# A decoder layer on one core: softmax ahead of V's low part on VectorE, the bias on GpSimd, output weights split earlier, x in smaller first loads

## The chip, the core and the metric

One core of a Trainium2 chip runs the whole program. The metric is device microseconds (us) of one execution; lower is better. The kernel before took 1337.56 us, the median of 3 runs (1335.4 to 1338.81).

## The reference

A decoder layer in three parts over 32 sequences of 64 tokens, 512 channels, all in float32: grouped-query attention, cross-attention, and a feed-forward part with sign weights. The change lies in the first part:

```python
q = rope((x @ Wq) as 32 heads of 128)
k = rope((x @ Wk) as 8 groups of 128)
v = (x @ Wv) as 8 groups of 128
probs = softmax(where(causal, q @ k.T * D ** -0.5, -inf))
x = layernorm(x + (probs @ v) @ Wo + bo)
```

Each group of keys and values serves four query heads.

## The kernel before, in words

Every float32 product is made from a high part in a reduced format and a low part, the rest: `a_high*w_high + a_low*w_high + a_high*w_low`. So each operand is first copied (the high part) and then subtracted from its source (the low part). ScalarE copies high parts out of PSUM and VectorE subtracts to get the low ones (`low`, line 826); for the weights VectorE copies (lines 834, 840, 860) and GpSimd subtracts (lines 1185, 1190).

The attention part is a loop over 8 groups `g`, and in each over 4 chunks `c` of 512 tokens: 32 iterations `n`, written out for the first and the last group and rolled in a loop for the six between (`over_groups`). The order of the work is written out by hand in an `iteration` function for each engine, and semaphores are the only tie between the engines. In iteration `n` the pieces for chunk `n` and the rest of the chunk before, `m = n - 1`, are interleaved.

TensorE, in order: five projections of the rotated kind (one key tile, four query tiles; `project`, lines 331 to 333, 12 matmuls each) and the value projection; the transposes of the probabilities of `m` after the fourth; then `mix` of `m` (lines 355, 356), the transposes of V (line 422), the scores of `n` (line 379, 64 small matmuls, a signal after each half), and four output projections `out_project(m, 0..3)` (lines 365 to 367, 12 matmuls each). Projection `r` of these waits for `o_low(r)`, and for `r >= 2` also for `add(r - 2)`, as two PSUM banks take turns. The first projection of iteration `n + 1` waits for `v_low` of `n`, whose PSUM bank it takes.

VectorE, in order: the products with the cosine (`times_cos`, line 875); `turn_low` (the low part of the transposed probabilities); `mixed_low` 0 and 1 (the tiles `o_low`); the two halves of `v_low`, which wait for ScalarE's `v_high`; the value columns of the next group's weights in the last chunk of a group (line 834); `shift(n)`, six instructions, two halves each of mask add (885), row maximum (891) and subtraction (895); `add(m, 0)` and `mixed_low(m, 2)`, `add(m, 1)` and `mixed_low(m, 3)`; then sums (903), reciprocals (907) and normalisation (913); `add(m, 2)` and `add(m, 3)`. In the first group the output bias is added to the residual rows `resid` by VectorE (line 856), for chunk 0 between the fourth and fifth cosine product, for the others at the end of their iteration. In each first chunk of a group the output weights' high part `wo_high` is copied at the end of the iteration.

ScalarE, in order: the swapped halves for the rotation (`swapped`), `v_turn`, `o_high` 0 and 1, four instructions of `v_high`, `o_high` 2, two exponentials (line 657), `o_high` 3.

GpSimd, in order: for each of the five rotated tiles a product with the sine (line 1197) and the sum (line 1205); in the last chunk of a group the six low parts of the next group's weights (line 1185); in the first chunk `wo_low` (line 1190), which waits for `wo_high`.

SyncE issues the loads. At the start: constants, the key weights, all of chunk 0 of x, the rest of the first weights, the bias row, chunks 1 to 3 of x. Later loads wait for the buffer they refill; the cross-attention's weights wait until the bias has been added to all 16 tiles (`biased`), since the bias row shares their memory.

Of the kernel before, what the change touches and what calls it, by code (L numbers as in the profile page):

```python
# [29 lines left out]
ALU = mybir.AluOpType  # L30
ACT = mybir.ActivationFunctionType
AX_X = mybir.AxisListType.X
F32 = mybir.dt.float32
F32R = mybir.dt.float32r

P = 128
BANK = 512
B, T, C = 32, 64, 512
TOKENS = B * T
G, REP, D = 8, 4, 128  # L40
KT = C // P
CHUNK = 512
CHUNKS = TOKENS // CHUNK
PAIRS = CHUNK // P
TILES = TOKENS // P
GCOLS = (REP + 2) * D
# [21 lines left out]
def decoder_layer(nc, x, ctx, wqkv, wo, attn_bo, consts, x_wq, x_bq, x_wk, x_bk, x_wv, x_bv,  # L68
                  x_wo, x_bo, f_w, f_bias, f_gate, f_in, f_out, out):
    outer = ExitStack()  # L70
    with outer:
        def sem(name):
            return outer.enter_context(nc.semaphore(name))
# [85 lines left out]
        routing_turn = sb(two, "routing_turn", [PARTS, P], F32R)  # L159


        x_loaded = [sem(f"x_loaded{c}") for c in range(CHUNKS)]
        const_loaded, bo_loaded = sem("const_loaded"), sem("bo_loaded")
        wk_loaded, wqkv_loaded, wo_loaded = sem("wk_loaded"), sem("wqkv_loaded"), sem("wo_loaded")
        x_turned, x_high_done, x_low_done = sem("x_turned"), sem("x_high_done"), sem("x_low_done")
# [74 lines left out]
        def _(sp):  # L240
            sp.dma_start(const[:, :], consts).then_inc(const_loaded, 16)
            xt = x.rearrange("(i p) c -> p i c", p=P)

            sp.dma_start(stage[:, :, 0:D], wqkv[0, :, :, 0:D]).then_inc(wk_loaded, 16)
            for c in range(CHUNKS):
                sp.dma_start(resid[:, c * PAIRS:(c + 1) * PAIRS, :],
                             xt[:, c * PAIRS:(c + 1) * PAIRS, :]).then_inc(x_loaded[c], 16)
                if c == 0:
                    sp.dma_start(stage[:, :, D:GCOLS], wqkv[0, :, :, D:GCOLS]).then_inc(wqkv_loaded, 16)
                    sp.dma_start(bo_row, attn_bo.partition_broadcast(P)).then_inc(bo_loaded, 16)  # L250

            def load_wo(g):
                sp.wait_ge(w_low_done, PROJ_TILES * (g + 1))
# [56 lines left out]
        def _(pe):  # L310
# [2 lines left out]

            def turn_x(c):

                pe.wait_ge(x_loaded[c], 16)
                for t in range(c * PAIRS, (c + 1) * PAIRS):
                    if t >= 6:
                        pe.wait_ge(x_low_done, t - 5)
                    for k in range(KT):  # L320
                        last = nc.tensor.transpose(ps[:, 2 + t % 6, k * P:(k + 1) * P],
                                                   resid[:, t, k * P:(k + 1) * P], ident)
                    last.then_inc(x_turned, 1)
# [496 lines left out]
        def _(dve):  # L820
# [3 lines left out]
            def low(dst, src, high):  # L824

                return v.tensor_tensor(dst, src, high, ALU.subtract)  # L826

            def split_w_high(g, n, j):


                cols = slice(j * D, (j + 1) * D)
                dve.wait_ge(wqkv_loaded, 16 * g + 16)
                dve.wait_ge(projected, PROJ_TILES * n + j + 1)
                v.tensor_copy(w_high[:, :, cols], stage[:, :, cols]).then_inc(w_high_done, 1)
# [12 lines left out]
                        ps[:, 2 + t % 6, :].rearrange("p (k t) -> p k t", k=KT),  # L847
                        hi.bitcast(F32)).then_inc(x_low_done, 1)

            def add_bias(c):  # L850

                if c == 0:
                    dve.wait_ge(x_turned, TILES)
                    dve.wait_ge(bo_loaded, 16)
                for t in range(c * PAIRS, (c + 1) * PAIRS):
                    v.tensor_tensor(resid[:, t, :], resid[:, t, :], bo_row, ALU.add).then_inc(biased, 1)

            def split_first_w_high(j):
                cols = slice(j * D, (j + 1) * D)
                v.tensor_copy(w_high[:, :, cols], stage[:, :, cols]).then_inc(w_high_done, 1)  # L860
# [191 lines left out]
            def sign_tile(k):  # L1052
# [5 lines left out]
                dve.wait_ge(sign_step, 3 * k + 2)  # L1058
                v.tensor_tensor(sign_w[:, k, :], raw_w[:, k, :], below[:, :], ALU.subtract).then_inc(sign_step, 1)

            def iteration(n, g, c, first, last_group):
                m, mc = n - 1, (c - 1) % CHUNKS
                first_group = isinstance(g, int) and g == 0
                last_chunk = last_group and c == CHUNKS - 1
                last_of_group = c == CHUNKS - 1 and not last_group
                times_cos(n, c, 0)
                if first:
                    split_x_low(1)
                if last_of_group:
                    split_w_high(g + 1, n, 0)  # L1070
                times_cos(n, c, 1)
                if last_of_group:
                    split_w_high(g + 1, n, 1)
                for j in range(2, ROPE_TILES):
                    if first and j < CHUNKS:
                        split_x_low(j)
                    times_cos(n, c, j)
                    if last_of_group:
                        split_w_high(g + 1, n, j)
                    if first and j == REP - 1:  # L1080
                        add_bias(0)
                    if j == REP - 1 and not first:
                        turn_low(m)
                if not first:
                    mixed_low(m, 0)
                    mixed_low(m, 1)
                dve.wait_ge(v_high_done, n + 1)
                if first:
                    dve.wait_ge(zeroed, 1)
                for b in range(2):  # L1090
                    rows = slice(b * T, (b + 1) * T)
                    last = low(v_low[rows, :, b, :], ps[rows, BANK_PROJ, :].rearrange("p (r d) -> p r d", r=PAIRS),
                               v_high[rows, :, b, :].bitcast(F32))
                last.then_inc(v_low_done, 1)
                if last_of_group:
                    split_w_high(g + 1, n, REP + 1)
                if last_chunk:
                    dve.wait_ge(projected, ALL * PROJ_TILES)
                    first_stats(0)
                shift(n)  # L1100
                if not first:
                    if first_group:
                        dve.wait_ge(biased, n * PAIRS)
                    add(m, mc, 0)
                    mixed_low(m, 2)
                    add(m, mc, 1)
                    mixed_low(m, 3)
                sums(n)
                normalise_probs(n)
                if not first:  # L1110
                    if last_chunk:
                        dve.wait_ge(bias_loaded, BIASES)
                    add(m, mc, 2)
                    if last_chunk:
                        dve.wait_ge(small_loaded, SMALL)
                        sign_tile(0)
                    add(m, mc, 3)
                if first_group:
                    if c:
                        add_bias(c)  # L1120
                if c == 0:
                    split_wo_high(g, None if first else n)

            def finish(n):

# [53 lines left out]
        def _(pool):  # L1179
# [13 lines left out]
            def rotate(n, c, j, first):  # L1193
# [7 lines left out]
                if j == 0 and not first:  # L1201
# [3 lines left out]
                gp.tensor_tensor(dst, by_cos[:, slot, :].rearrange("p (b t) -> p b t", t=T), part,  # L1205
                                 ALU.add).then_inc(rotated, 1)

            for j in range(PROJ_TILES):
                split_w_low(0, j)

            def iteration(n, g, c, first, last_group):
                rotate(n, c, 0, first)
                for j in range(1, ROPE_TILES):
                    rotate(n, c, j, first)
                if c == CHUNKS - 1 and not last_group:
                    for j in range(PROJ_TILES):
                        split_w_low(g + 1, j)
                if c == 0:
                    split_wo_low(g)

            over_groups(pool, iteration, lambda n: None)


# [126 lines left out]
```

## Time and profile before

| | |
|---|---|
| median of 3 runs | 1337.56 us (1335.4 to 1338.81) |
| the profiled execution | 1334.24 us, of which the span of the trace is 1332.5 us |
| TensorE busy | 1224.7 us (92%) |
| VectorE, ScalarE, GpSimd busy | 830.7, 568.1, 638.2 us |
| mean granted TensorE clock | 0.973 of full speed |
| attention part | the first some 1146 us; the rest is cross-attention and feed-forward |

PE is TensorE's matmuls, PEld its weight loads, DVE is VectorE, ACT ScalarE, POOL GpSimd, SP SyncE. In a row of the timeline stand the start and the duration in us, the engine, the line of the kernel, the operation with output and inputs, and how many such instructions in a row; in brackets the idle time of the engine just before and what ended it. TensorE's matmuls are pipelined, so that a row's duration is longer than its distance to the next.

### The profile page before, as it was taken

What the parts mean: (1) busy time and instruction counts of PE and PEld (TensorE: products, weight loads), DVE (VectorE), ACT (ScalarE), POOL (GpSimd) and SP (SyncE); (2) the same over time, 40 slices, a digit from 0 to 9 for tenths busy, and PEclk for the clock granted to TensorE, in tenths of its full rate; (3) what the DMA queues carried; (4) which work ended last, traced back from release to release, by engine and by line L of the source; (5) the groups of instructions that cost most, each with busy time, mean ns of one, the idle gap of its engine ahead of it and who ended that gap; (6) DMA issues with size and microseconds to landing.
All of it is one profiled execution on the core that took longest, in us unless ns stands there. A gap on an engine that the chain in (4) does not pass through costs nothing.

```text
span 1332.5 us, 25962 instructions
## 1 busy us (share of the span) xinstructions
PE 1224.7 (92%) x9952; PEld 1015.2 (76%) x9952; DVE 830.7 (62%) x1413; ACT 568.1 (43%) x994; POOL 638.2 (48%) x610
## 2 busy tenths in 40 slices
PE   7799999999999999999999999999999998788875
PEld 6688788878887888778887788788878887666664
DVE  6567655665556555645564656555665556789983
ACT  4344334434444444444444444334434445245552
POOL 5533644354435353635354533544354433367774
PEclk9899999999999999999999999999999999989996
DMA  6100110000100010001000100010000002001110
GB/s 218 50 1 1 37 48 1 1 33 1 48 1 33 1 48 1 32 1 48 0 1 33 48 1 1 33 48 1 0 32 1 0 1 68 26 27 65 51 40 34
DMA packets 12879, 37.26 MB, mean 28 GB/s; under 512 B 2736, under 2 KB 3376, under 8 KB 10848
## 3 DMA queue, kind: packets, MB, share of 16 engines
q1 hardware_dynamic: 12768, 35.61, 7.7%
q8 instruction: 91, 1.49, 0.5%
q14 instruction: 20, 0.16, 0.0%
HBM read 31.41 MB, written 4.19 MB: 27 GB/s over the span
## 4 chain that ended last, share of the span: by engine, by line
PE 62%; DVE 20%; issue 8%; ACT 6%; POOL 3%; DMA 0%; DVEq 0%; SPq 0%; ACTq 0%; POOLq 0%
PE ps L332 13%; PE ps L331 13%; PE ps L333 13%; PE ps L365 5%; ACT v_high L636 5%; PE ps L367 5%; PE ps L366 5%; DVE prob L885 3%; DVE row_max L891 3%; PE ps L355 2%; PE ps L356 2%; PE ps L342 2%; DVE v_low L826 2%; DVE prob L895 2%; DVE o_low L826 2%
## 5 line engine op out<-in xcount | busy, mean ns | idle before, releaser
L1197 POOL TENSOR_TENSOR swapped<-swapped,const 128x512 f32<-128x512 f32 x160 | 207.2, 1295 | 433.8 <-ACT swapped L636 431.2
L636 ACT ACTIVATE swapped<-ps 64x512 f32<-64x512 f32 x320 | 189.9, 593 | 436.4 <-PE ps L333 396.8
L331 PE MATMUL ps<-x_high,w_high 128*128 128x512 f32 x768 | 302.7, 394 | 5.6 <-DVE by_cos L875 4.1
L332 PE MATMUL ps<-x_low,w_high 128*128 128x512 f32 x768 | 299.6, 390 | 2.5 <-issue 2.3
L333 PE MATMUL ps<-x_high,w_low 128*128 128x512 f32 x768 | 299.9, 390 | 0.0
L875 DVE TENSOR_TENSOR by_cos<-ps,const 128x512 f32<-128x512 f32 x160 | 110.6, 692 | 271.3 <-ACT swapped L636 204.5
L365 PE MATMUL ps<-wo_high,o_high 128*128 128x512 f32 x512 | 210.8, 412 | 40.4 <-DVE o_low L826 40.4
L367 PE MATMUL ps<-wo_high,o_low 128*128 128x512 f32 x512 | 203.6, 398 | 0.0
L366 PE MATMUL ps<-wo_low,o_high 128*128 128x512 f32 x512 | 203.5, 397 | 0.0
L1205 POOL TENSOR_TENSOR q_rot<-by_cos,swapped 128x512 f32<-128x512 f32 x128 | 167.0, 1305 | 13.5 <-DVE by_cos L875 4.1
L331 PEld LDWEIGHTS ps<-x_high,w_high 128*128 128x128 f32 x768 | 144.7, 188 | 35.7 <-DVE by_cos L875 4.8
L333 PEld LDWEIGHTS ps<-x_high,w_low 128*128 128x128 f32 x768 | 144.4, 188 | 33.4 <-issue 3.5
L332 PEld LDWEIGHTS ps<-x_low,w_high 128*128 128x128 f32 x768 | 144.7, 188 | 28.9
L365 PEld LDWEIGHTS ps<-wo_high,o_high 128*128 128x128 f32 x512 | 98.4, 192 | 75.0 <-DVE o_low L826 53.5
L939 DVE TENSOR_TENSOR resid<-ps,resid 128x512 f32<-128x512 f32 x128 | 87.8, 686 | 53.7 <-PE ps L367 53.7
L367 PEld LDWEIGHTS ps<-wo_high,o_low 128*128 128x128 f32 x512 | 98.3, 192 | 21.9
L366 PEld LDWEIGHTS ps<-wo_low,o_high 128*128 128x128 f32 x512 | 98.6, 193 | 18.9
L636 ACT ACTIVATE o_high<-ps 128x512 fp32r<-128x512 f32 x128 | 72.5, 593 | 80.4 <-PE ps L367 80.1
L826 DVE TENSOR_TENSOR o_low<-ps,o_high 128x512 fp32r<-128x512 f32 x128 | 84.9, 684 | 34.3 <-ACT o_high L636 34.3
L1190 POOL TENSOR_TENSOR wo_low<-stage,wo_high 128x2048 fp32r<-128x2048 f32 x8 | 36.9, 4609 | 133.7 <-DVE wo_high L840 133.7
L826 DVE TENSOR_TENSOR pt<-ps,pt 64x512 fp32r<-64x512 f32 x128 | 88.2, 689 | 15.9 <-ACT pt L636 13.8
L826 DVE TENSOR_TENSOR v_low<-ps,v_high 64x512 fp32r<-64x512 f32 x64 | 44.1, 689 | 77.7 <-ACT v_high L636 77.3
(106 smaller groups left out, 1786.1 us busy)
## 6 DMA issues: line engine op xcount, KB each, us to landing
stage<-in_wqkv SPq DMA_DIRECT2D x7, 1536.0 KB, 6.8
stage<-in_wo SPq DMA_DIRECT2D x8, 1024.0 KB, 4.9
resid<-in_x SPq DMA_DIRECT2D x4, 1024.0 KB, 12.6
ctx_t<-in_ctx SPq DMA_DIRECT2D x16, 256.0 KB, 3.0
out<-final SPq DMA_DIRECT2D x16, 256.0 KB, 2.4
stage<-in_wqkv SPq DMA_DIRECT2D x1, 1280.0 KB, 8.5
raw_w<-in_f_w SPq DMA_DIRECT2D x1, 1024.0 KB
stage<-in_wqkv SPq DMA_DIRECT2D x1, 256.0 KB, 3.4
```

The costliest lines, as they stand in the source:

```text
L331: mm(acc, w_high[:, k, cols], x_high[:, k, tok], start=(k == 0), stop=False)
L332: mm(acc, w_high[:, k, cols], x_low[:, k, tok], start=False, stop=False)
L333: last = mm(acc, w_low[:, k, cols], x_high[:, k, tok], start=False, stop=(k == KT - 1))
L365: mm(acc, o_high[:, r % 2, h, :], wo_high[:, h, :], start=(h == 0), stop=False)
L366: mm(acc, o_high[:, r % 2, h, :], wo_low[:, h, :], start=False, stop=False)
L367: last = mm(acc, o_low[:, r % 2, h, :], wo_high[:, h, :], start=False, stop=(h == REP - 1))
L636: return nc.scalar.activation(dst, src, ACT.Copy)
L826: return v.tensor_tensor(dst, src, high, ALU.subtract)
L875: v.tensor_tensor(by_cos[:, slot, :].rearrange("p (b t) -> p b t", t=T), ps[:, bank, :].rearrange("p (b t) -> p b t", t=T), cos.unsqueeze( ...
L939: v.tensor_tensor(tile, ps[:, BANK_ACC + r % 2, :], tile, ALU.add).then_inc(resid_added, 1)
L1197: gp.tensor_tensor(part, part, sin.unsqueeze(1).to_broadcast([P, 8, T]), ALU.mult)\
L1205: gp.tensor_tensor(dst, by_cos[:, slot, :].rearrange("p (b t) -> p b t", t=T), part, ALU.add).then_inc(rotated, 1)
```

## The change

Four edits. On VectorE, `shift(n)`, `add(m, 0)` and `mixed_low(m, 2)` come ahead of `v_low` (now `values_low`), and the value columns of the next group's weights behind `mixed_low(m, 3)`. The bias is added by GpSimd, at the end of each iteration of the first group. The first `wo_high` is copied where VectorE added the bias for chunk 0. Chunk 0 of x comes in four loads of one tile each, the first of them ahead of the key weights, TensorE waits for each tile by itself, and the bias row is loaded last.

```diff
         @block.sync
-            sp.dma_start(stage[:, :, 0:D], wqkv[0, :, :, 0:D]).then_inc(wk_loaded, 16)
-            for c in range(CHUNKS):
+            for t in range(PAIRS):
+                sp.dma_start(resid[:, t, :], xt[:, t, :]).then_inc(x_tile_loaded[t], 16)
+                if t == 0:
+                    sp.dma_start(stage[:, :, 0:D], wqkv[0, :, :, 0:D]).then_inc(wk_loaded, 16)
+            sp.dma_start(stage[:, :, D:GCOLS], wqkv[0, :, :, D:GCOLS]).then_inc(wqkv_loaded, 16)
+            for c in range(1, CHUNKS):
                 sp.dma_start(resid[:, c * PAIRS:(c + 1) * PAIRS, :],
                              xt[:, c * PAIRS:(c + 1) * PAIRS, :]).then_inc(x_loaded[c], 16)
-                if c == 0:
-                    sp.dma_start(stage[:, :, D:GCOLS], wqkv[0, :, :, D:GCOLS]).then_inc(wqkv_loaded, 16)
-                    sp.dma_start(bo_row, attn_bo.partition_broadcast(P)).then_inc(bo_loaded, 16)
+            sp.dma_start(bo_row, attn_bo.partition_broadcast(P)).then_inc(bo_loaded, 16)
...
         @block.tensor
             def turn_x(c):
-                pe.wait_ge(x_loaded[c], 16)
+                if c:
+                    pe.wait_ge(x_loaded[c], 16)
                 for t in range(c * PAIRS, (c + 1) * PAIRS):
+                    if c == 0:
+                        pe.wait_ge(x_tile_loaded[t], 16)
...
         @block.vector
             def iteration(n, g, c, first, last_group):
...
                     if first and j == REP - 1:
-                        add_bias(0)
+                        split_wo_high(0, None)
...
                 if not first:
                     mixed_low(m, 0)
                     mixed_low(m, 1)
-                dve.wait_ge(v_high_done, n + 1)
-                if first:
-                    dve.wait_ge(zeroed, 1)
-                for b in range(2):
...
-                last.then_inc(v_low_done, 1)
-                if last_of_group:
-                    split_w_high(g + 1, n, REP + 1)
                 if last_chunk:
                     dve.wait_ge(projected, ALL * PROJ_TILES)
                     first_stats(0)
                 shift(n)
                 if not first:
                     if first_group:
                         dve.wait_ge(biased, n * PAIRS)
                     add(m, mc, 0)
                     mixed_low(m, 2)
+                values_low(n, first)
+                if not first:
                     add(m, mc, 1)
                     mixed_low(m, 3)
+                if last_of_group:
+                    split_w_high(g + 1, n, REP + 1)
                 sums(n)
                 normalise_probs(n)
...
-                if first_group:
-                    if c:
-                        add_bias(c)
-                if c == 0:
-                    split_wo_high(g, None if first else n)
+                if c == 0 and not first:
+                    split_wo_high(g, n)
...
         @block.gpsimd
+            def add_bias(c):
+                if c == 0:
+                    pool.wait_ge(x_turned, TILES)
+                    pool.wait_ge(bo_loaded, 16)
+                for t in range(c * PAIRS, (c + 1) * PAIRS):
+                    gp.tensor_tensor(resid[:, t, :], resid[:, t, :], bo_row, ALU.add).then_inc(biased, 1)
...
                 if c == 0:
                     split_wo_low(g)
+                if isinstance(g, int) and g == 0:
+                    add_bias(c)
```

`values_low` holds the lines taken out of VectorE's iteration, unchanged.

## Rows read from the trace of the kernel before

**Rows 1.** The page's chain that ended last, shares by engine.

```profile
PE 62%; DVE 20%; issue 8%; ACT 6%; POOL 3%; DMA 0%; DVEq 0%; SPq 0%; ACTq 0%; POOLq 0%
```

**Rows 2.** Waits of TensorE: who waited for whom, us in total, times, longest.

```profile
PE ps L365 <- DVE o_low L826: 40.4, 31, 2.1
```

**Rows 3.** Timeline of TensorE in an iteration in mid-run, scores and output projections.

```profile
379.62 2.09 PE L379 MATMUL ps<-k_rot,q_rot 128*64 128x64 f32 x64
...
386.99 0.39 PE L367 MATMUL ps<-wo_high,o_low 128*128 128x512 f32 x1
388.60 0.50 PE L365 MATMUL ps<-wo_high,o_high 128*128 128x512 f32 x1 [1.22 <-DVE o_low L826]
```

**Rows 4.** Timeline of VectorE in the same iteration.

```profile
382.25 1.39 DVE L826 TENSOR_TENSOR v_low<-ps,v_high 64x512 fp32r<-64x512 f32 x2 [2.39 <-ACT v_high L636]
383.67 1.29 DVE L885 TENSOR_TENSOR prob<-ps,const 128x512 f32<-128x512 f32 x2
...
387.26 0.68 DVE L939 TENSOR_TENSOR resid<-ps,resid 128x512 f32<-128x512 f32 x1
387.86 0.68 DVE L826 TENSOR_TENSOR o_low<-ps,o_high 128x512 fp32r<-128x512 f32 x1
```

**Rows 5.** Timeline of ScalarE in the same iteration.

```profile
384.75 0.60 ACT L636 ACTIVATE o_high<-ps 128x512 fp32r<-128x512 f32 x1 [2.54 <-PE ps L367]
...
387.91 0.58 ACT L636 ACTIVATE o_high<-ps 128x512 fp32r<-128x512 f32 x1
```

**Rows 6.** Timeline of TensorE, last chunk of a group (the next iteration).

```profile
413.83 2.08 PE L379 MATMUL ps<-k_rot,q_rot 128*64 128x64 f32 x64
...
423.45 0.50 PE L365 MATMUL ps<-wo_high,o_high 128*128 128x512 f32 x1 [1.87 <-DVE o_low L826]
```

**Rows 7.** Timeline of GpSimd, the same iteration.

```profile
413.19 7.71 POOL L1185 TENSOR_TENSOR w_low<-stage,w_high 128x512 fp32r<-128x512 f32 x6
```

**Rows 8.** Timeline of VectorE, bias adds of chunk 0 and chunk 1.

```profile
31.34 5.26 DVE L856 TENSOR_TENSOR resid<-resid,blocks 128x512 f32<-128x512 f32 x4
...
83.72 2.49 DVE L856 TENSOR_TENSOR resid<-resid,blocks 128x512 f32<-128x512 f32 x4
```

**Rows 9.** Busy time in stretches of 5 us; granted clock, DMA share, GB/s stand last.

```profile
60.00:65.00 5.00, 5.00 (x18) 4.00 (x17) 3.74 (x6) 4.16 (x8) 4.64 (x5) 0.73 0.07 11
...
420.00:425.00 5.00, 3.13 (x13) 2.25 (x13) 5.00 (x9) 1.72 (x3) 0.90 (x1) 0.95 0.52 193
425.00:430.00 5.00, 5.00 (x18) 3.96 (x17) 2.91 (x7) 0.00 (x0) 0.00 (x0) 0.71 0.06 23
...
1120.00:1125.00 5.00, 4.96 (x15) 3.92 (x16) 4.05 (x9) 0.88 (x1) 0.00 (x0) 0.66 0.00 0
```

**Rows 10.** Timeline of TensorE, start of the run and iterations 0 and 1.

```profile
7.87 3.65 PE L321 MATMUL ps<-const,resid 128*128 128x128 f32 x16 [7.87 <-DMA resid<-in_x]
...
38.76 3.64 PE L379 MATMUL ps<-k_rot,q_rot 128*64 128x64 f32 x64 [0.84 <-POOL q_rot L1205]
...
50.12 0.50 PE L331 MATMUL ps<-x_high,w_high 128*128 128x512 f32 x1 [2.07 <-DVE by_cos L875]
...
58.82 0.50 PE L331 MATMUL ps<-x_high,w_high 128*128 128x512 f32 x1 [2.08 <-DVE by_cos L875]
```

**Rows 11.** Timeline of VectorE, iteration 0.

```profile
40.39 1.39 DVE L826 TENSOR_TENSOR v_low<-ps,v_high 64x512 fp32r<-64x512 f32 x2 [3.19 <-ACT v_high L636]
...
48.25 1.22 DVE L840 CAST wo_high<-stage 128x2048 fp32r<-128x2048 f32 x1
```

**Rows 12.** Timeline of GpSimd, iteration 0.

```profile
33.73 1.73 POOL L1197 TENSOR_TENSOR swapped<-swapped,const 128x512 f32<-128x512 f32 x1
...
49.55 4.61 POOL L1190 TENSOR_TENSOR wo_low<-stage,wo_high 128x2048 fp32r<-128x2048 f32 x1 [10.94 <-DVE wo_high L840]
```

**Rows 13.** Timeline of SyncE, the first load of output weights.

```profile
20.28 0.34 SPq L254 DMA_DIRECT2D stage<-in_wo  x1
```

**Rows 14.** The page's DMA issues: count, KB each, median us to landing.

```profile
stage<-in_wo SPq DMA_DIRECT2D x8, 1024.0 KB, 4.9
```

More of the change, by code:

```diff
@@ L159, in decoder_layer @@
         routing_turn = sb(two, "routing_turn", [PARTS, P], F32R)
-        x_loaded = [sem(f"x_loaded{c}") for c in range(CHUNKS)]
+        x_loaded = {c: sem(f"x_loaded{c}") for c in range(1, CHUNKS)}
+        x_tile_loaded = [sem(f"x_tile_loaded{t}") for t in range(PAIRS)]
         const_loaded, bo_loaded = sem("const_loaded"), sem("bo_loaded")
@@ L848, in split_x_low @@
                         hi.bitcast(F32)).then_inc(x_low_done, 1)
-            def add_bias(c):
-                if c == 0:
[L853 to L856, printed above, removed]
             def split_first_w_high(j):
@@ L1059, in sign_tile, with values_low @@
                 v.tensor_tensor(sign_w[:, k, :], raw_w[:, k, :], below[:, :], ALU.subtract).then_inc(sign_step, 1)
+            def values_low(n, first):
+                dve.wait_ge(v_high_done, n + 1)
+                if first:
+                    dve.wait_ge(zeroed, 1)
+                for b in range(2):
+                    rows = slice(b * T, (b + 1) * T)
+                    last = low(v_low[rows, :, b, :], ps[rows, BANK_PROJ, :].rearrange("p (r d) -> p r d", r=PAIRS),
+                               v_high[rows, :, b, :].bitcast(F32))
+                last.then_inc(v_low_done, 1)
             def iteration(n, g, c, first, last_group):
@@ L1086, in iteration @@
                     mixed_low(m, 1)
-                dve.wait_ge(v_high_done, n + 1)
-                if first:
-                    dve.wait_ge(zeroed, 1)
-                for b in range(2):
-                    rows = slice(b * T, (b + 1) * T)
-                    last = low(v_low[rows, :, b, :], ps[rows, BANK_PROJ, :].rearrange("p (r d) -> p r d", r=PAIRS),
-                               v_high[rows, :, b, :].bitcast(F32))
-                last.then_inc(v_low_done, 1)
-                if last_of_group:
-                    split_w_high(g + 1, n, REP + 1)
                 if last_chunk:
@@ L1117, in iteration @@
                     add(m, mc, 3)
-                if first_group:
-                    if c:
-                        add_bias(c)
-                if c == 0:
-                    split_wo_high(g, None if first else n)
+                if c == 0 and not first:
+                    split_wo_high(g, n)
             def finish(n):
```

## The prediction

> **What bounds the kernel now.** I read the chain of waits first. TensorE holds 62% of it and VectorE 20%, [rows 1], though by the table TensorE is busy for 92% of the span: a busy engine that must still stop for another one. Who stops it stands in the list of TensorE's waits: one line carries nearly all of the attention part, 31 waits of `out_project` for `o_low`, 40.4 us in total and 1.3 on average, one in each iteration that has a chunk behind it [rows 2]. The timeline of one iteration shows the place. TensorE ends `out_project(m, 1)` at about 387.2 and stands still for 1.22 us, until `o_low(2)` is written at 388.54 [rows 3, 4]. And VectorE, which writes it, had stood still for 2.39 us for ScalarE's `v_high` just before `v_low` [rows 4], with the softmax of the same iteration queued behind it. Its scores start at 379.62 and take 2.09 [rows 3], so they were there by 381.7. The bound is thus an order on VectorE, not its load.
>
> **Softmax ahead of V's low part.** The six instructions of `shift` took from 383.67 to 387.26, 0.60 each [rows 4]. In the new order the first half can start at 380.8 (half of the scores), the second mask add at 381.8, and five instructions from there end at 384.8. `add(m, 0)` needs `out_project(m, 0)`, which had ended when ScalarE began `o_high` 2 at 384.75; `o_low(2)` needs that tile, done at 385.35 [rows 5]. So the add runs 384.9 to 385.5 and `o_low(2)` to 386.1. TensorE asks for it at 387.2: 1.0 us to spare, and the wait is gone.
>
> What is late next? `v_low` (1.4) now lies between `o_low(2)` and `add(m, 1)`: it ends at 387.5, the add at 388.1. ScalarE's `o_high` 3, which began at 387.91 behind the exponentials [rows 5], has those ahead of it some 1.4 earlier and waits only for `out_project(m, 1)`: done at 388.1. `o_low(3)` ends at 388.8. TensorE wants it after `out_project(m, 2)`; two of these took from 381.7 to 387.2 [rows 3], 2.75 each, so at 389.95, with 1.2 to spare. `v_low` at 387.5 is needed by the next projection, at 392.7. Nothing else in the iteration moves relative to TensorE, and in the last chunk of all `first_stats` fits into the time in which VectorE waited.
>
> **The last chunk of a group** is tighter: GpSimd makes `w_low` from 413.19 on, and five of the six tiles (the sixth now comes later) last to 419.6 at 1.29 each [rows 7]. The scores start at 413.83 [rows 6], so the subtractions, 4.0 behind them by the count above, begin at 417.8, beside GpSimd. These read two tiles in SBUF. What that does is shown by the bias adds, also with two such operands: 1.31 each beside GpSimd, 0.62 alone [rows 8]. So the two subtractions take 1.4 longer, 0.4 more than there is to spare; I take a wait of 0.5 in these 7 iterations, 3.5 in all (bounds: 0, if they slip through, and 11, the second rival). The trace of before never shows this overlap for the subtractions, since they ran when GpSimd was done.
>
> The Trainium skill (SBUF — State Buffer, section "SBUF: two separate sides") speaks against the change here: GpSimd and a VectorE instruction with two SBUF inputs take the port pair that they share as an exclusive lock for a whole instruction. By it each subtraction may wait a full GpSimd instruction, and the sum would be that of the second rival; the rows on the bias adds agree that they block each other.
>
> So this part gives 40.4 - 3.5 = 36.9.
>
> **The clock.** After some waits the granted clock fell to the lower of its two levels, 1.2 GHz: after the 1.87 us at 423.45 [rows 6] the stretches read 0.95 and 0.71 of full speed [rows 9], which costs 5 x (0.05 + 0.29) = 1.7 us. I find this at five of the seven ends of a group, where the wait is 1.8 to 1.9; never after the waits of 1.2 or less; and once more at the last chunk of all, 5 x 0.34 = 1.7 [rows 9]. If the long waits go, six dips go: 10.2. Bounds: 0, if they stay, and 10.2.
>
> **The start.** Three edits together, counted from TensorE's first transposes, which waited until 7.87 for all of chunk 0; 16 of them then took 3.65 [rows 10]. With four loads three quarters of that, 2.7, lie ahead of the last tile's landing, as the same bytes are loaded ahead of it. But chunk 1 of x is behind the same bytes as before, less the bias row, and TensorE will ask for it earlier: between 0 and 2.7, I take 2.0. SyncE issues three DMAs more, all ahead of work that has to wait for bytes anyway.
>
> The bias for chunk 0 left VectorE 5.26 us late for the fifth cosine product [rows 8]; a copy of 1.22 [rows 11] takes its place. The last sum `q_rot`, for which the scores at 38.76 had waited [rows 10], then follows its sine product, which ended at 35.46 [rows 12], and with 1.3 of its own ends at 36.8: 1.9 earlier. The copy waits for a load that is issued behind GpSimd's first six `w_low`, before at 20.28 [rows 13], and takes 4.9 [rows 14]: landed by 25.2 at the latest, while the copy is due at 31.34 less the 2.0 of above. The wait costs nothing; with 4 us less to spare the fifth product, queued behind the copy, would pay for it.
>
> Against this, the first softmax now runs ahead of `v_low`, on which the next projection waits (it ended at 41.78 [rows 11]). Scores from 34.9, at the full clock 2.1 long; five instructions to 40.0; 1.4 more beside `wo_low`, which GpSimd now makes here; `v_low` to 42.8, 1.0 later in spite of the 3.9 gained, and the projection with it.
>
> Then the real gain: `wo_low` (4.61) no longer stands ahead of iteration 1's rotation [rows 12], so the two waits for the cosine go, 2.07 + 2.08 [rows 10], and the dip after them, 5 x 0.27 = 1.35 [rows 9]: 5.5. GpSimd goes from the last sum (34.8 with the 2.0) to `wo_low` (39.4) and the bias adds, four at 1.3 to 1.7 (46.2 at the latest); the first sine product is due some 4 behind 42.8, when a projection of 2.75 and a swap are done. TensorE's longer rest ahead of that projection may bring a dip of its own, about 1.5. Sum: 5.5 - 1.0 - 1.5 = 3.0, between 0 and 7.
>
> The other bias adds (2.49 at the end of an iteration [rows 8]) delayed nobody on VectorE, and GpSimd stands idle from its last sum to the next rotation; the subtractions may meet the last of the four there, 0.7, within the 1.0 to spare: nothing either way. The cross-attention's weights are loaded behind `biased`, hundreds of microseconds ahead of their use. `split_w_high` of the value columns moves back behind `mixed_low(m, 3)`, and GpSimd's sixth `w_low` with it; the projection that needs it is the last of six in the next iteration.
>
> **Sum.** 36.9 + 10.2 + 3.0 = 50.1 off the profiled 1334.24: 1284.1. The median of before lies 3.3 above that execution; dips that come in five of seven places or in seven would make just such a difference, and they go, so I add nothing: **1284**.
>
> **Rivals.**
>
> *The dips stay.* The clock falls for a reason other than the long waits. For it: two equal waits had no dip. Against: none is found after short ones. 1284 + 10 = 1294.
>
> *GpSimd blocks VectorE at the seven ends of a group.* Each subtraction waits a whole `w_low`, 2 x 1.29 = 2.6, less 1.0 to spare: 1.6 instead of 0.5, 7.7 more; a wait of that length sits close to those that had a dip, and five of them add 8.5. 1292 to 1300, say 1298. For it: how the bias adds lengthened [rows 8]; against: only 1.4 more for two there.
>
> *The start gives it back.* Chunk 1 lands as late as before, and `v_low` behind the blocked softmax costs 3 us more: 1284 + 6 = 1290.
>
> *The wait moves (slower).* `v_low` now stands ahead of `o_low(3)`. If ScalarE's `o_high` 3 or `add(m, 1)` came so late that TensorE stopped ahead of `out_project(m, 3)` in all 31 iterations, it would begin to cost when `o_low(3)` is 1.2 later than counted and make the kernel slower from 1.6 more (50.1 / 31). At 2.1 per iteration, the longest such wait now [rows 2], it is 65 us against 50: 1349, without any dips. Against: both spare times above.
>
> *The change does not reach the wait*, because `o_low(2)` hangs on `o_high` 2 and not on VectorE: excluded by its end at 385.35, 1.8 before TensorE asks [rows 5].
>
> **Chances.** Forecast 0.65 (own range 1276 to 1290), dips stay 0.10, blocking 0.14, start 0.05, no change 0.03, slower 0.03. A difference of 0.3%, 4 us, is about what a measurement can tell: faster 0.94, same 0.03, slower 0.03. The range takes in the first three rivals, and below the forecast the bounds without blocking (3.5) and with a start of 7 (4), and a little for the tail: 1273 to 1300.
>
> **What would show it.** The line of waits for `o_low` falls from 40.4 to under 5, all of it in last chunks of a group; VectorE's `shift` starts about 1.2 behind the scores' start; subtractions of about 1.3 each beside `w_low`; granted clock 1.00 between 100 and 1090; no wait for the cosine in iteration 1. It is wrong if TensorE waits ahead of `out_project(m, 3)`, or if the clock dips where no wait stands.

## The result, and the profile after

The changed kernel takes 1306.53 us (median of 4 runs, 1304.03 to 1306.95), the kernel before in the same session 1337.17: a ratio of 0.9767 [0.975, 0.9785]. The forecast was 1284 with a range of 1273 to 1300. The sign was right; the time lies 22 us above the forecast and outside the range.

The wait that the change was aimed at is gone. In the list of TensorE's waits of the kernel after (waiting line, releaser, us in total, times, longest) no line of its matmuls for `o_low` is left of the 40.4 us of [rows 2]; its weight loads keep one of 3.9 us in 7, at the ends of the groups. New at the head of the list is a wait for nothing that the profile shows, `issue`:

```profile
PE ps L338 <- issue: 15.2, 5, 3.4
...
PE ps L337 <- DVE v_low L832: 5.9, 1, 5.9
PE ps L337 <- issue: 5.4, 5, 1.3
PE ps L385 <- POOL q_rot L1204: 2.5, 7, 0.7
```

Five times in each line: that is how often the rolled loop of the six middle groups turns back to its head. The kernel before has the same line, small enough to be passed over:

```profile
PE ps L332 <- issue: 2.3, 4, 0.7
```

The page's chain of waits says the same for the kernel after: VectorE's share fell from 20% to 9%, that of `issue` rose from 8% to 16% [rows 1]. GpSimd's rose too, from 3% to 12%, but in the attention part TensorE's own waits for it come to only 2.5 us.

```profile
PE 60%; issue 16%; POOL 12%; DVE 9%; ACT 2%; DMA 0%; POOLq 0%; SPq 0%; DVEq 0%; ACTq 0%
```

The timeline of VectorE in the iteration that answers to [rows 3, 4] (its scores start at 369.55) shows the new order:

```profile
370.75 0.69 DVE L883 TENSOR_TENSOR prob<-ps,const 128x512 f32<-128x512 f32 x1 [0.97 <-PE ps L385]
...
373.47 1.28 DVE L893 TENSOR_TENSOR prob<-prob,row_max 128x512 f32<-128x512 f32 x2
374.68 0.69 DVE L937 TENSOR_TENSOR resid<-ps,resid 128x512 f32<-128x512 f32 x1
375.31 0.69 DVE L832 TENSOR_TENSOR o_low<-ps,o_high 128x512 fp32r<-128x512 f32 x1
375.92 1.38 DVE L832 TENSOR_TENSOR v_low<-ps,v_high 64x512 fp32r<-64x512 f32 x2
377.34 0.69 DVE L937 TENSOR_TENSOR resid<-ps,resid 128x512 f32<-128x512 f32 x1
378.03 0.69 DVE L832 TENSOR_TENSOR o_low<-ps,o_high 128x512 fp32r<-128x512 f32 x1
```

The first mask add starts 1.2 behind the scores' start, `o_low(2)` is done at 376.0, 6.4 behind it (the prediction: 6.5), `o_low(3)` at 378.7, 9.2 behind it (predicted 9.2), and TensorE waits for neither.

The last chunk of a group, the timelines of GpSimd and VectorE, where the subtractions run beside GpSimd's `w_low`:

```profile
405.33 1.29 POOL L1184 TENSOR_TENSOR w_low<-stage,w_high 128x512 fp32r<-128x512 f32 x1
406.59 1.74 POOL L1184 TENSOR_TENSOR w_low<-stage,w_high 128x512 fp32r<-128x512 f32 x1
...
406.16 1.01 DVE L893 TENSOR_TENSOR prob<-prob,row_max 128x512 f32<-128x512 f32 x1
407.10 1.78 DVE L893 TENSOR_TENSOR prob<-prob,row_max 128x512 f32<-128x512 f32 x1
408.80 0.68 DVE L937 TENSOR_TENSOR resid<-ps,resid 128x512 f32<-128x512 f32 x1
409.40 0.68 DVE L832 TENSOR_TENSOR o_low<-ps,o_high 128x512 fp32r<-128x512 f32 x1
```

They take 2.71 together, 1.35 each on average against 0.64 alone, as forecast from [rows 8]. The average hides how: each subtraction ends 0.55 behind the `w_low` beside it (406.62 and 407.17, 408.33 and 408.88), and the `w_low` that began during the first subtraction took 1.74, where the four before it took 1.27 to 1.29. It is so at all seven ends of a group. The Trainium skill (SBUF — State Buffer, section "SBUF: two separate sides") has the two engines exclude each other for whole instructions where VectorE reads two inputs from SBUF and GpSimd reads SBUF too; these rows agree with that.

Then the turn of the loop itself, TensorE's timeline. The last output projection of the group ends, and the next instruction is the first one of the loop's body:

```profile
415.47 0.39 PE L373 MATMUL ps<-wo_high,o_low 128*128 128x512 f32 x1
416.96 0.49 PE L337 MATMUL ps<-x_high,w_high 128*128 128x512 f32 x1 [1.10 <-issue]
...
417.76 0.40 PE L337 MATMUL ps<-x_high,w_high 128*128 128x512 f32 x1
421.23 0.59 PE L338 MATMUL ps<-x_low,w_high 128*128 128x512 f32 x1 [3.08 <-issue]
421.61 0.63 PE L339 MATMUL ps<-x_high,w_low 128*128 128x512 f32 x1
...
424.17 0.62 PE L339 MATMUL ps<-x_high,w_low 128*128 128x512 f32 x1
424.60 0.43 PE L337 MATMUL ps<-x_high,w_high 128*128 128x512 f32 x1
```

TensorE stands still for 1.10 and then, four matmuls later, for 3.08, though no semaphore is missing; the matmuls behind it come every 0.43 us instead of every 0.23, so at the lower of the clock's two levels (1.2 GHz). At the same place of the kernel before stood one wait of 0.55. What else happened there is seen on SyncE's queue and in the busy times by 1 us (PE, weight loads, VectorE, ScalarE, GpSimd, then granted clock, DMA share, GB/s):

```profile
414.56 0.33 SPq L257 DMA_DIRECT2D stage<-in_wo  x1
```

```profile
416.00:417.00 1.00, 0.04 (x1) 0.04 (x1) 0.85 (x2) 0.00 (x0) 0.00 (x0) 1.00 0.64 254
417.00:418.00 1.00, 1.00 (x4) 0.81 (x5) 0.00 (x0) 0.00 (x0) 0.00 (x0) 1.00 1.02 434
418.00:419.00 1.00, 0.15 (x1) 0.00 (x0) 0.00 (x0) 0.00 (x0) 0.00 (x0) 1.00 0.75 303
419.00:420.00 1.00, 0.00 (x0) 0.00 (x0) 0.00 (x0) 0.00 (x0) 0.00 (x0) 1.00 0.00 0
...
422.00:423.00 1.00, 1.00 (x4) 0.76 (x3) 0.00 (x0) 0.00 (x0) 0.00 (x0) 0.50 0.00 0
```

The next group's output weights (1 MB) are loaded across the turn. This load waits for the sixth `w_low`, the one of the value columns, whose copy on VectorE the change put behind `mixed_low(m, 3)`. In the kernel before, the load was issued at 421.07 and the turn came at 430.6: it had landed.

Where the time went in the two profiled executions is counted by the starts of the scores, which cut the span without gaps. The last column is the prediction's own sum, divided by the same cuts:

| stretch | before, us | after, us | gained | predicted |
|---|---|---|---|---|
| start to the scores of iteration 1 | 68.45 | 66.66 | 1.8 | 3.0 |
| 25 iterations that hold no turn | 855.94 | 820.40 | 35.5 | 27.9 |
| 5 iterations over a turn | 185.80 | 199.71 | -13.9 | 15.3 |
| from the scores of iteration 31 on | 222.31 | 218.03 | 4.3 | 3.8 |
| span | 1332.5 | 1304.8 | 27.7 | 50.0 |

Of the 22.3 missing, the turns lack 29.2 and the start 1.2; the ordinary iterations and the tail gave 8.1 more.

### The profile page after: what moved, and what is told of

It is laid out like the page before. It is cut to its first block, busy times and chain, and to the rows that moved or that the text cites. A ratio compares the mean times of both kernels' runs of the same rounds, so it can differ in the third digit from the quotient of the medians.

```text
span 1304.8 us, 25965 instructions
## 1 busy us (share of the span) xinstructions
PE 1221.5 (94%) x9952; PEld 1018.8 (78%) x9952; DVE 836.5 (64%) x1397; ACT 566.3 (43%) x994; POOL 661.8 (51%) x626
## 3 DMA queue, kind: packets, MB, share of 16 engines
q8 instruction: 91, 1.49, 0.5%
## 4 chain that ended last, share of the span: by engine, by line
PE 60%; issue 16%; POOL 12%; DVE 9%; ACT 2%; DMA 0%; POOLq 0%; SPq 0%; DVEq 0%; ACTq 0%
PE ps L337 10%; PE ps L338 10%; PE ps L339 10%; PE ps L371 7%; PE ps L373 6%; PE ps L372 6%; PE ps L385 4%; POOL swapped L1196 4%; POOL q_rot L1204 3%; POOL wo_low L1189 2%; PE ps L348 1%; PE ps L361 1%; PE ps L362 1%; DVE stats L942 1%; ACT pt L642 1%
## 5 line engine op out<-in xcount | busy, mean ns | idle before, releaser
L337 PE MATMUL ps<-x_high,w_high 128*128 128x512 f32 x768 | 308.3, 401 | 12.7 <-DVE v_low L832 5.9
L338 PE MATMUL ps<-x_low,w_high 128*128 128x512 f32 x768 | 305.2, 397 | 15.2 <-issue 15.2
L339 PE MATMUL ps<-x_high,w_low 128*128 128x512 f32 x768 | 305.2, 397 | 0.0
L371 PE MATMUL ps<-wo_high,o_high 128*128 128x512 f32 x512 | 204.0, 398 | 0.9
L373 PE MATMUL ps<-wo_high,o_low 128*128 128x512 f32 x512 | 199.5, 390 | 0.0
L372 PE MATMUL ps<-wo_low,o_high 128*128 128x512 f32 x512 | 199.4, 389 | 0.0
L339 PEld LDWEIGHTS ps<-x_high,w_low 128*128 128x128 f32 x768 | 147.8, 192 | 47.4 <-issue 16.2
L337 PEld LDWEIGHTS ps<-x_high,w_high 128*128 128x128 f32 x768 | 148.1, 193 | 45.5 <-issue 7.5
L338 PEld LDWEIGHTS ps<-x_low,w_high 128*128 128x128 f32 x768 | 147.8, 192 | 30.0
L373 PEld LDWEIGHTS ps<-wo_high,o_low 128*128 128x128 f32 x512 | 96.1, 188 | 20.6
L642 ACT ACTIVATE v_high<-ps 64x512 fp32r<-64x512 f32 x128 | 75.7, 592 | 26.3 <-PE ps L428 25.2
```

The costliest lines, as they stand in the source:

```text
L337: mm(acc, w_high[:, k, cols], x_high[:, k, tok], start=(k == 0), stop=False)
L338: mm(acc, w_high[:, k, cols], x_low[:, k, tok], start=False, stop=False)
L339: last = mm(acc, w_low[:, k, cols], x_high[:, k, tok], start=False, stop=(k == KT - 1))
L371: mm(acc, o_high[:, r % 2, h, :], wo_high[:, h, :], start=(h == 0), stop=False)
L372: mm(acc, o_high[:, r % 2, h, :], wo_low[:, h, :], start=False, stop=False)
L373: last = mm(acc, o_low[:, r % 2, h, :], wo_high[:, h, :], start=False, stop=(h == REP - 1))
```

## The experiments

Two accounts of the turns stood against each other. *Theory A:* TensorE's instructions for the loop's head must be fetched when the loop turns, and the fetch waits behind the load of output weights, which the change moved there. *Theory B:* the fetch itself takes that long; in the kernel before, TensorE's stop for `o_low` and the low clock behind it let the fetch run ahead, and without a stop it shows. Ratios are to the kernel before, timed beside each; the last two columns are of one profiled execution each.

| run | us | ratio | `issue` waits at turns, us | five distances over a turn, us |
|---|---|---|---|---|
| kernel after | 1306.53 | 0.9767 [0.975, 0.9785] | 20.6 | 199.7 |
| a1_load_after_turn | 1297.73 | 0.9707 [0.9675, 0.9739] | 13.4 | 187.2 |
| a2_load_earlier | 1299.98 | 0.9724 [0.969, 0.9757] | 14.3 | 191.2 |
| a3_no_loop | 1274.52 | 0.9533 [0.9501, 0.9564] | 0 | 165.3 |
| b1_before_load_at_turn | 1355.08 | 1.0121 [1.0082, 1.016] | 16.0 | 204.2 |
| c1_stop_before_turn | 1303.16 | 0.9749 [0.9722, 0.9776] | 4.5 | 186.2 |
| b2_before_no_loop | 1325.13 | 0.9909 [0.988, 0.9938] | 0 | 177.3 |
| d3_softmax_order_alone | 1307.84 | 0.9785 [0.9755, 0.9816] | 20.2 | 198.5 |
| d1_one_load_of_chunk_0 | 1307.67 | 0.9777 [0.9751, 0.9803] | 20.8 | 199.4 |
| e1_no_loop_v_low_first_once | 1271.43 | 0.951 [0.9495, 0.9525] | 0 | not counted |
| a3_no_loop_again | 1271.7 | 0.9505 [0.9492, 0.9518] | 0 | not counted |

**Is it the loop at all?** The kernel after, with the six groups written out for the compute engines (SyncE's own loop stays rolled):

```diff
-            with eng.Fori(1, G - 1) as g:
+            for g in range(1, G - 1):
```

> The changed kernel with the six middle groups written out for the compute engines in place of the rolled loop, so that nothing turns; the loads stay where the change puts them. Both theories: the ten waits and the low clock after them go, 1306 - 34 = 1272 us. If the load holds up the fetch of instructions in a straight stream as well, waits of 1 us and more stay at the ends of the groups, 7 places instead of 5.

1274.52 us, 32 less than the kernel after. The waits for `issue` at the turns are gone, and the list begins with the parts behind the attention:

```profile
PE ps L560 <- DVE routing L1032: 14.4, 14, 2.1
```

The load is issued at 407.22, 1.2 ahead of the group's end as in the kernel after, and now disturbs nobody. TensorE's timeline passes from one group to the next at full rate:

```profile
408.14 0.39 PE L373 MATMUL ps<-wo_high,o_low 128*128 128x512 f32 x1
408.37 0.39 PE L337 MATMUL ps<-x_high,w_high 128*128 128x512 f32 x1
```

So the whole 34.4 us by which the five distances exceed this run's (199.7 - 165.3) hang on the turn. They are the waits and the low clock behind them: over the 20 us from each turn on, the mean granted clock of the kernel after was 0.83, 0.91, 0.83, 0.91 and 0.83, a loss of 13.8 us, and 20.6 + 13.8 = 34.4. The Trainium skill (Runtime: NRT & Kernel Launch, section "Instruction fetch mechanics") says that a taken branch to a target outside the fetched window makes the engine wait for a DMA fetch of its instructions; the waits that stand only where the loop turns, and go with it, agree.

**Is it the load?** In the kernel after, the load held back until three projections of the next group are done:

```diff
             def load_wo(g):
                 sp.wait_ge(w_low_done, PROJ_TILES * (g + 1))
+                if not isinstance(g, int) or g >= 1:
+                    sp.wait_ge(projected, PROJ_TILES * CHUNKS * g + 3)
```

> The changed kernel, with the load of the output weights issued only when the third projection of the new group is done, so that no big load is in flight when the rolled loop of groups turns. Theory A (TensorE's next instructions have to be fetched at the turn, and the fetch waits behind the 1 MB load that the change has moved to just that moment): the two waits per turn (1.1 and 3.0 us, five turns) fall to 0.7 or less, the low clock after them goes, the distance of the scores over a turn falls from 39.4 to 40.5 to some 33.6, the kernel takes 1276 us. Theory B (the fetch at the turn shows because TensorE no longer stops ahead of it; the load has no part in it): unchanged, 1306, waits of 1.1 and 3.0.

1297.73: by the medians the load explains about 9 of the 32, by the five distances 12.5 of the 34.4 (199.7 - 187.2; in its profile the stretch from the scores of iteration 31 on is 2.8 us longer than in the kernel after). The waits shrink and do not go, with no load in flight. TensorE's timeline at the same turn:

```profile
413.94 0.39 PE L375 MATMUL ps<-wo_high,o_low 128*128 128x512 f32 x1
414.94 0.49 PE L339 MATMUL ps<-x_high,w_high 128*128 128x512 f32 x1 [0.61 <-issue]
...
417.83 0.39 PE L340 MATMUL ps<-x_low,w_high 128*128 128x512 f32 x1 [1.71 <-issue]
```

The busy times by 1 us show a small transfer around it, 16 GB/s for 1 us, so 16 KB:

```profile
412.00:413.00 1.00, 1.00 (x6) 0.84 (x5) 1.00 (x5) 0.00 (x0) 0.86 (x1) 1.00 0.06 16
...
415.00:416.00 1.00, 1.00 (x4) 0.79 (x5) 0.31 (x1) 0.00 (x0) 0.00 (x0) 1.00 0.07 16
```

That is the size of a packet on the page's instruction queue (91 packets, 1.49 MB; 80 in a3, where nothing turns). The trace's records of DMA packets show them as two packets of that queue, 412.35 to 413.34 and 415.44 to 416.53. Two such packets stand at each of the 40 turns in the eight profiles with a rolled loop, and every one of the 62 waits for `issue` there ends 1.2 to 1.8 us after one of them does. With no load in flight (before, a1, a2, c1) the second starts 2.0 to 2.6 us after the end of the first. With the load across the turn (after, b1, d1, d3) it is 3.4 to 4.8, and the start falls within 0.4 us of the end of the load's data: in the kernel after, at 418.85 and 419.03. So the waits are for instructions, and the load delays the second packet. What the packets hold is not recorded.

The other way round, the load put onto the turn of the kernel before, nothing else changed:

```diff
             def load_wo(g):
                 sp.wait_ge(w_low_done, PROJ_TILES * (g + 1))
+                if not isinstance(g, int) or g >= 1:
+                    sp.wait_ge(out_projected, PAIRS * CHUNKS * g - 5)
```

> The kernel before, its order untouched, with the load of the output weights held back until the third output projection of a group's last chunk is done, so that it is in flight when the loop turns. Theory A: the wait of 0.5 to 0.7 us at each of the five turns grows to 3 or 4, and the kernel is slower by 5 x 3 = 15 us or more, 1352. Theory B: unchanged, 1337.

1355.08: 16.6 us slower than the kernel before, measured beside it (1355.08 - 1338.5). Its list of TensorE's waits:

```profile
PE ps L367 <- DVE o_low L828: 39.9, 31, 2.1
PE ps L334 <- issue: 16.0, 5, 3.4
```

`o_low` is as before, and `issue` rises from 2.3 to 16.0. Both directions thus show that a load across the turn lengthens the fetch, but in the kernel after this is the smaller part.

In a2 the value columns were copied ahead of `shift` instead, so that the load goes out earlier, at 409.25:

```diff
+                if last_of_group:
+                    split_w_high(g + 1, n, REP + 1)
                 shift(n)
...
-                if last_of_group:
-                    split_w_high(g + 1, n, REP + 1)
```

> The changed kernel, with the copy of the value columns of the next group's weights back ahead of the softmax (in VectorE's wait for the scores), so that GpSimd's sixth low part and the load behind it come some 4 us earlier and the load ends about where the loop turns. Theory A: waits at the turns fall from 20.6 us in total to under 8, 1280 to 1295 us. Theory B: unchanged, 1306.

1299.98, and 14.3 us of `issue` waits are left, where Theory A wanted under 8: nearly what holding the load back gave. It pays with a wait of about 0.3 for `o_low` in the last chunks of a group.

**What hid the fetch before?** a1, and in the last chunk of a group alone the old order of VectorE, so that TensorE stops there again:

```diff
+                if last_of_group:
+                    values_low(n, first)
+                    split_w_high(g + 1, n, REP + 1)
...
                 shift(n)
...
-                values_low(n, first)
+                if not last_of_group:
+                    values_low(n, first)
```

> a1_load_after_turn (no load in flight at a turn), with the old order of VectorE in the last chunk of a group alone, so that TensorE again stops for 1.9 us ahead of the third output projection there, one projection pair ahead of the turn. Theory B (the fetch behind the turn takes a fixed time from when TensorE's front end reaches the branch, and a stop of the array ahead of the turn hides it): the ten waits at the turns fall from 13.4 us to under 4, seven waits for o_low of 1.9 us come back, and the time stays near a1's, 1298 +- 6. Rival (a fixed wait per turn, whatever stood ahead of it): 13.4 us of waits stay, the stops come on top, 1311 or more.

1303.16, and the waits for `issue` fall from 13.4 to 4.5, close to the forecast of under 4. Six of the seven stops are 1.87 to 1.88 us, the one in group 0 is 3.96. TensorE's timeline, the stop and the turn 7 us behind it, and the turn before this one:

```profile
415.21 0.50 PE L373 MATMUL ps<-wo_high,o_high 128*128 128x512 f32 x1 [1.87 <-DVE o_low L834]
415.55 0.40 PE L374 MATMUL ps<-wo_low,o_high 128*128 128x512 f32 x1
...
422.23 0.39 PE L375 MATMUL ps<-wo_high,o_low 128*128 128x512 f32 x1
422.46 0.39 PE L339 MATMUL ps<-x_high,w_high 128*128 128x512 f32 x1
```

```profile
286.81 0.49 PE L340 MATMUL ps<-x_low,w_high 128*128 128x512 f32 x1 [1.90 <-issue]
```

At the turn of 422 nothing waits, and so at one more of the five; at the other three one wait is left where a1 has two: 1.90, 1.71 and 0.92. What differs is the stretch behind the stop. Where the clock fell there, the first of the two packets starts 3.6 to 4.4 us ahead of TensorE's last matmul before the turn, and the waits are 0, 0 and 0.92; where it did not fall, 2.7 ahead, and 1.90 and 1.71 are left. In a1 it is 1.6, in the kernel before 3.8 to 4.3. So B holds for what a1 left: a stop, and the slow stretch behind it, keep TensorE back while the fetch goes on, and the further back it is kept, the more of the fetch is hidden. It is no gain: the five distances are the same within 1 us (186.2 against 187.2), as the stop costs what the fetch did, and the kernel pays for it also in groups 0 and 6, where no turn follows.

**Is the low clock the loop's?** The kernel before with its groups written out (the edit of a3):

> The kernel before, with the six middle groups written out for the compute engines. The five turns cost it 11.6 us by the distances of the scores (37.2 against 34.85 where a group ends without a turn): waits of 0.5 to 0.7 and a stretch at the low clock at each. If the low clock there comes from the stop of 1.9 us (as the prediction had it), it stays and only the waits go: 1334. If it belongs to the loop, all of it goes: 1326. Against a3_no_loop this gives what the change is worth without turns.

1325.13. The stops for `o_low` are all there (39.5 us in 31), but of the seven stops of 1.8 at a group's end only two are now followed by a low clock (five of seven in the kernel before): two distances of 36.43 against 34.79 to 34.83. The time is that of the forecast's second case, but the low clock did not go whole. A stop of that length brings it at some places and not at others, in either kernel; what decides is open. The same run gives a check on the working of the prediction: from b2 to a3, without turns on either side, the change is worth 1325.13 - 1274.52 = 50.6 us, and the prediction's sum was 50.1. That they meet is luck: the five iterations at the group ends gave 12.0 of the 15.3 predicted (177.3 - 165.3), and the 25 others 35.3 instead of 27.9.

**Which edit carries the gain?** The kernel before with the new order on VectorE alone (`values_low` and the value columns behind the softmax, as in the change's diff, the other three edits left out):

> The kernel before with nothing but the new order on VectorE (softmax, first add and third low tile ahead of V's low part; value columns behind). If the order carries the result: the 31 waits for o_low are gone, the waits at the turns are there (20 us), and the other three edits are worth what the prediction gave them for the start, about 3: 1309.5; if the start is worth less than it seemed, 1307. If the waits at the turns came from the bias on GpSimd or the loads of x, they would be absent here: 1275.

1307.84 against 1306.53 of all four: the order carries 29.3 of 30.6 us, and the rest is within the intervals. Its `issue` waits are those of the kernel after, so the turn's cost comes with the order too. And the kernel after with one load for chunk 0 of x:

```diff
-            for t in range(PAIRS):
-                sp.dma_start(resid[:, t, :], xt[:, t, :]).then_inc(x_tile_loaded[t], 16)
...
+            sp.dma_start(resid[:, 0:PAIRS, :], xt[:, 0:PAIRS, :]).then_inc(x_tile_loaded[0], 16)
```

> The changed kernel with chunk 0 of x in one load again, behind the key weights. If the four loads are worth the 2.0 us of the prediction: 1308.5. If the first projection, earlier but at the lower clock, and chunk 1 of x, landing when it did before, have eaten the gain (the trace of the changed kernel has the first projection 2.1 us earlier and its end only 0.15): no difference, 1306.5 +- 1, and the scores of iteration 0 start at 36.9 +- 0.3 as in the changed kernel.

1307.67, 1.1 more than the kernel after: not to be told from it. In its profile the scores of iteration 0 start at 38.89, 2.0 later than in the kernel after and against the second forecast; its first projection ran at the low clock, as in the kernel after.

**Can the start's new wait be had back?** In a3, `v_low` of iteration 0 alone put ahead of `shift`:

```diff
+                if first:
+                    values_low(n, first)
...
-                values_low(n, first)
                 if not first:
+                    values_low(n, first)
```

> a3_no_loop with V's low part ahead of the softmax in iteration 0 alone, where TensorE has nothing else to do than to wait for it (5.8 us in the changed kernel). Theory: the wait of 5.8 us falls to 1 or 2, but VectorE's softmax then delays the first cosine product of iteration 1 by some 3, on which the third projection waits: 2 us gained, 0.998 of a3 or less. Rival: the delay of the cosine takes all of it, the same time as a3.

> The same kernel as a3_no_loop, beside the one above on the same chip: 1274 +- 2, no wait of TensorE between the scores of iteration 1 and those of 31.

1271.43 against 1271.70: no difference, as the rival had it. The wait moves, as TensorE's timeline shows:

```profile
40.32 0.50 PE L337 MATMUL ps<-x_high,w_high 128*128 128x512 f32 x1 [1.12 <-DVE v_low L832]
...
50.32 0.79 PE L337 MATMUL ps<-x_high,w_high 128*128 128x512 f32 x1 [4.26 <-DVE by_cos L873]
```

What the first projection no longer waits for, the third waits for. The fastest kernel of the study is a3, written out: 0.9505 [0.9492, 0.9518] of the kernel before (medians of 5 and 9 runs).

## Why the prediction missed

**The wait for `o_low`: right.** It went but for a remnant, for the reason given. `v_low` between `o_low(2)` and `add(m, 1)` made nobody wait, and the rival in which the wait moves to `o_low(3)` did not come. In the last chunks the subtractions took what was forecast (1.35 each on average), so that the rival with a whole `w_low` ahead of each was too dear. Of the 0.5 of waiting that followed, 0.3 came: TensorE's row shows no wait, but the matmul that needs `o_low(2)`, which ended at 410.1, starts 0.53 behind the one ahead of it instead of 0.23.

```profile
409.60 0.39 PE L373 MATMUL ps<-wo_high,o_low 128*128 128x512 f32 x1
410.13 0.50 PE L371 MATMUL ps<-wo_high,o_high 128*128 128x512 f32 x1
```

Over seven such places 2.0 us were lost, where 3.5 had been counted.

**The size per iteration: too small.** The distance of two scores fell from 34.24 on average to 32.82 in the 25 iterations, 1.42, where the waits in them sum to 28.93, 1.16 each. A wait's row gives only TensorE's idle time between modelled ends; the matmul before it also takes its full 0.39 instead of the 0.23 to the next start, and the first one behind it takes longer to the next as well (0.34, 388.60 to 388.94 behind the wait of [rows 3]). The two make 0.27 and are got back too. About 7 us more than predicted.

**The turn of the loop: the step that failed.** The prediction said "Nothing else in the iteration moves relative to TensorE", and counted the five low clocks at the group ends as gained. But one thing keeps its own time, whatever TensorE does: the fetch of TensorE's instructions at the turn. With the stop of 1.87 gone [rows 6], TensorE is at the branch earlier than its instructions are. And the load, whose chain the prediction followed only to its user ("the last of six in the next iteration"), stood in the fetch's way. The `issue` waits of 2.3 us in the kernel before were the sign: the turn was already paying, with the stop as cover. The price: 34.4 us over five turns, 20.6 of it waits and 13.8 the low clock behind them. By a1's distances the load is 12.5 us of it; by c1 and a3 the rest is the fetch and its clock.

**The dips: a wait stood ahead of each, but they did not go.** The rule "the clock falls after long waits" stood in so far as each dip of the kernel after between 100 and 1090 us followed one: the turn made five pairs of new ones. That a long wait brings a dip did not stand: in b2 it was so at two of seven. The rival "the dips stay" had the outcome at these five places and another reason, and it was priced at 10 us without the waits themselves. No rival held the mechanism; the two rivals that were nearest in time (1294 and 1298) came out there by other ways. Between 100 and 1090 us the clock dips after the turns and nowhere else; written out (a3), only in its last chunk of all.

**The start: 1.8 instead of 3.0.** TensorE began its transposes at 4.12 instead of 7.87 and the first projection at 10.84 instead of 12.93, but that projection ran at half rate, a matmul every 0.43 us up to 14.84 (read from the starts, as the records of the clock begin at 15.04), and ended 0.15 earlier than before:

```profile
10.84 0.80 PE L337 MATMUL ps<-x_high,w_high 128*128 128x512 f32 x1 [1.41 <-DVE x_low L832]
11.43 0.63 PE L338 MATMUL ps<-x_low,w_high 128*128 128x512 f32 x1
11.86 0.63 PE L339 MATMUL ps<-x_high,w_low 128*128 128x512 f32 x1
...
36.85 2.08 PE L385 MATMUL ps<-k_rot,q_rot 128*64 128x64 f32 x64 [0.71 <-POOL q_rot L1204]
...
44.79 0.80 PE L337 MATMUL ps<-x_high,w_high 128*128 128x512 f32 x1 [5.85 <-DVE v_low L832]
```

Scores of iteration 0 start 1.9 earlier, where 1.9 for the bias and 2.0 for the four loads had been counted. Which of the two was lost depends on the clock of the first projection, and the runs do not tie that to the edits: it ran at half rate in b1 too, which starts as the kernel before does (scores at 41.63 instead of 38.76), and at full rate in a2, which starts as the kernel after does. At half rate the loads are worth their 2.0 (38.89 without them in d1), and the slow projection costs as much. At full rate, in a2, the transposes of the next chunk waited 1.38 for their load, and the scores began at 36.67, hardly ahead of the 36.85: chunk 1 is behind the same bytes as before, which the prediction had named as its lower bound. The wait for `v_low` and the two cosine waits that went (none is left in iteration 1) came as predicted.

**The sum.** 1284 predicted; the turns add 29, the start 1, the larger gain per iteration and the tail take 8 back: 1306. As the prediction had no term for the turn, its range could not reach there.

## What to carry to other kernels

A wait that goes takes its cover with it: before counting it as gained, list what else ran in its shade, and the engine's own instruction fetch belongs on that list wherever a rolled loop turns. Small `issue` waits at a loop's head are a price already being paid, and a run with the loop written out shows how large it can get (here 32 us of 1306). And a moved step is followed to the end of its chain: a copy of 0.4 us on VectorE moved a load of 1 MB onto the turn.

## What the hardware showed that was not expected

- A turn of the loop costs TensorE 2.7 us of waiting on average with no load in flight (13.4 over five turns, a1) and 4.1 with a load of 1 MB across it (20.6). Where it had stopped for 1.87 us and run slowly about 7 us ahead, it is 0.7 or less in the kernel before and 0.92 or less in c1; with the stop alone (two turns of c1) 1.7 and 1.9 are left.
- A load on the queue of SyncE delays another engine's instructions: moved onto the turn of the otherwise unchanged kernel, it raised the waits from 2.3 to 16.0 us and the time by 16.6. The second packet of instructions then started 3.4 to 4.8 us after the end of the first instead of 2.0 to 2.6, as the load's data ended.
- Stops of 1.8 to 1.9 us were followed by the 1.2 GHz level at five of seven places in the kernel before and at two of seven in the same kernel written out; one such stretch made the distance of two scores 1.6 us longer (36.43 against 34.83). What decides stays open, as does how each single turn's cost splits into load and fetch: the waits at the five turns of one run differ by up to 0.7 us (2.3 to 3.0 in a1).
